# Counting marks of a graph filter: the running addition on GpSimd instead of VectorE

### What is the reference?

```python
filt = tanh(adj * adj) * (adj > 0)            # 8192 x 8192
vals, idx = top_k(filt, 350)                  # per row
new_adj = the kept values in place, else 0
h2 = tanh(x @ W_proj + b_proj)                # x: 8192 x 128
feat = relu(new_adj @ (h2 @ W_gcn) + b_gcn)
return layernorm(x + feat)                    # over the last axis
```

### What does the change do?

GpSimd now adds each pair's marks to `marks`; VectorE only writes the marks, in turns into two halves of `pair_mark`. GpSimd computes a block's deviations between two of these additions. A block's fold moves from tile 1 to tile 3 of the next block and works inside `marks` (no `marks_half`). The rows are scaled in place in `y_sb` (no `norm_sb`), so the next block's rows are written once they have been stored.

```diff
-        pair_mark = sb("pair_mark", [P, 2, 2 * IB], BF16)
+
+        pair_mark = sb("pair_mark", [P, 2, 2, 2 * IB], BF16)
         marks = sb("marks", [P, 2, 2 * IB], BF16)
-        marks_half = sb("marks_half", [P, 2, IB], BF16)
...
-        norm_sb = sb("norm_sb", [P, GROUPS, D], F32)
...
+        def additions(b, t):
+
+            return ADDS * b + t // 2 - 1
+
...
+        AT_STATISTICS = 7
+        AT_FOLD = 3
...
+        def add_up(pool, b, t):
+            if additions(b, t) > 0:
+                pool.wait_ge(added_up, additions(b, t))
+            nc.gpsimd.tensor_tensor(marks[:, :, :], marks[:, :, :], pair_mark[:, additions(b, t) % 2],
+                                    ALU.add).then_inc(added_up, 1)
...
-            with pool.Fori(0, EPILOGUES) as b:
-                statistics(pool, b, b, GROUPS)
+            for b in range(NIB):
+                for t in range(3, NT, 2):
+                    pool.wait_ge(paired, b * NT + t + 1)
+                    add_up(pool, b, t)
+                    if b > 0 and t == AT_STATISTICS:
+                        statistics(pool, b - 1, b - 1, GROUPS)
...
             def normalise(e, target, groups):
                 act.wait_ge(shift_ready, e + 1)
-                if not starts(e):
-                    act.wait_ge(stored, 16 * e)
                 for k in range(groups):
-                    last = nc.scalar.activation(norm_sb[:, k, :], y_sb[:, k, :], ACT.Identity,
+                    last = nc.scalar.activation(y_sb[:, k, :], y_sb[:, k, :], ACT.Identity,
                                                 bias=shift[:, k:k + 1], scale=rstd[:, k:k + 1])
                 last.then_inc(normed, 1)
                 act.wait_ge(normed, e + 1)
-                act.dma_start(target, norm_sb[:, 0:groups, :]).then_inc(stored, 16)
+                act.dma_start(target, y_sb[:, 0:groups, :]).then_inc(stored, 16)
...
             def count_pair(b, t):
...
                 s = t % R
-                n = b * PAIRS_OF_TILES + t // 2
                 tiles = ring[:, s - 1:s + 1, :, :].rearrange("p s (h c) i -> p s h (c i)", h=2)
-                target = marks if t == 1 else pair_mark
+                target = marks if t == 1 else pair_mark[:, additions(b, t) % 2]
                 dve.wait_ge(filtered, b * NT + t + 1)
                 if t == 1 and b > 0:
                     dve.wait_ge(block_folded, 2 * b)
-                elif t > 3:
-                    dve.wait_ge(added_up, ADDS * b + t // 2 - 1)
-                elif t == 3 and b > 0:
-                    dve.wait_ge(added_up, ADDS * b)
+                elif additions(b, t) > 1:
+
+                    dve.wait_ge(added_up, additions(b, t) - 1)
                 nc.vector.scalar_tensor_tensor(out=target[:, :, :], in0=tiles[:, :, 0, :], scalar=-1.0,
                                                in1=tiles[:, :, 1, :], op0=ALU.mult, op1=ALU.is_lt).then_inc(paired, 2)
-                if t == 1:
-                    return
-                dve.wait_ge(paired, 2 * (n + 1))
-                nc.vector.tensor_tensor(marks[:, :, :], marks[:, :, :], pair_mark[:, :, :], ALU.add).then_inc(added_up, 1)
...
                 if not starts(e):
-                    dve.wait_ge(normed, e)
+
+                    dve.wait_ge(stored, 16 * e)
...
+                    if t == AT_FOLD and not first:
+                        fold_marks(b - 1)
                     counting = t - FOLD_LAG
                     if counting > 0 and counting % 2:
                         count_pair(b, counting)
                     elif counting == -1 and not first:
                         count_pair(b - 1, NT - 1)
-                        fold_marks(b - 1)
```

More of the change, by code:

```diff
@@ L295, in _ @@
             sp.wait_ge(piece_normed, 1)
-            sp.dma_start(out_rows[NIB - 1, :, k0:k0 + ks, :], norm_sb[:, k0:k0 + ks, :]).then_inc(last_stored, 16)
+            sp.dma_start(out_rows[NIB - 1, :, k0:k0 + ks, :], y_sb[:, k0:k0 + ks, :]).then_inc(last_stored, 16)
             with sp.If(chosen > 0):
@@ L420, in _ @@
                 nc.scalar.copy(aggT[:, k0 * P:(k0 + ks) * P], piece_accumulator(n)).then_inc(piece_copied, 1)
-            act.wait_ge(stored, 16 * EPILOGUES)
             for n, (k0, ks) in enumerate(PIECES[:LAST]):
@@ L428, in _ @@
                 act.wait_ge(piece_scaled, n + 1)
-                act.dma_start(out_rows[last_b, :, k0:k0 + ks, :], norm_sb[:, k0:k0 + ks, :]).then_inc(
+                act.dma_start(out_rows[last_b, :, k0:k0 + ks, :], y_sb[:, k0:k0 + ks, :]).then_inc(
                     piece_stored, 16)
@@ L484, in count_pair @@
                     dve.wait_ge(block_folded, 2 * b)
-                elif t > 3:
-                    dve.wait_ge(added_up, ADDS * b + t // 2 - 1)
-                elif t == 3 and b > 0:
-                    dve.wait_ge(added_up, ADDS * b)
+                elif additions(b, t) > 1:
+                    dve.wait_ge(added_up, additions(b, t) - 1)
                 nc.vector.scalar_tensor_tensor(out=target[:, :, :], in0=tiles[:, :, 0, :], scalar=-1.0,
                                                in1=tiles[:, :, 1, :], op0=ALU.mult, op1=ALU.is_lt).then_inc(paired, 2)
-                if t == 1:
-                    return
-                dve.wait_ge(paired, 2 * (n + 1))
-                nc.vector.tensor_tensor(marks[:, :, :], marks[:, :, :], pair_mark[:, :, :], ALU.add).then_inc(added_up, 1)
             def fold_marks(b):
                 dve.wait_ge(added_up, ADDS * (b + 1))
-                nc.vector.tensor_tensor(marks_half[:, :, :].rearrange("p s i -> p (s i)"), marks[:, 0, :],
-                                        marks[:, 1, :], ALU.add).then_inc(block_folded, 1)
+                nc.vector.tensor_tensor(marks[:, 0, :], marks[:, 0, :], marks[:, 1, :],
+                                        ALU.add).then_inc(block_folded, 1)
                 dve.wait_ge(block_folded, 2 * b + 1)
@@ L502, in fold_marks @@
                     dve.wait_ge(counted, b)
-                nc.vector.tensor_tensor(marks_sum[:, :], marks_half[:, 0, :], marks_half[:, 1, :],
+                nc.vector.tensor_tensor(marks_sum[:, :], marks[:, 0, 0:IB], marks[:, 0, IB:2 * IB],
                                         ALU.add).then_inc(block_folded, 1)
@@ L571, in _ @@
             dve.wait_ge(x_loaded, 16 * NIB)
-            dve.wait_ge(normed, EPILOGUES)
+            dve.wait_ge(stored, 16 * EPILOGUES)
             for n, (k0, ks) in enumerate(PIECES):
@@ L606, in _ @@
                                            op0=ALU.add, op1=ALU.mult).then_inc(last_step, 1)
-            dve.wait_ge(stored, 16 * EPILOGUES)
             dve.wait_ge(last_step, 5)
             for k in range(k0, k0 + ks):
-                last = nc.vector.tensor_scalar(norm_sb[:, k, :], y_sb[:, k, :], moments[:, k, 0:1],
+                last = nc.vector.tensor_scalar(y_sb[:, k, :], y_sb[:, k, :], moments[:, k, 0:1],
                                                rstd[:, k:k + 1], ALU.subtract, ALU.mult)
@@ L614, in _ @@
             with dve.If(chosen > 0):
-                dve.wait_ge(piece_scaled, LAST)
+                dve.wait_ge(piece_stored, 16 * LAST)
+                dve.wait_ge(last_stored, 16)
                 BITS = 30
@@ L669, in _ @@
                     add_and_measure(EPILOGUES + r, 1, NIB + r + 1)
-                    dve.wait_ge(normed, EPILOGUES + r + 1)
+                    dve.wait_ge(stored, 16 * (EPILOGUES + r + 1))
         @block.tensor
```

### What did one profiled run look like?

One profiled execution on the slowest core, in us unless ns is written; L12 is line 12 of the kernel. 1 busy time (PEld: TensorE's weight loads), 2 busy tenths in 40 slices (PEclk: granted clock), 3 DMA queues, 4 the chain that ended last, 5 costly groups with the idle time before them and its releaser, 6 DMA issues.

```text
span 937.3 us, 6402 instructions
## 1 busy us (share of the span) xinstructions
PE 916.8 (98%) x2499; PEld 447.1 (48%) x2499; DVE 841.9 (90%) x443; ACT 813.9 (87%) x318; POOL 188.0 (20%) x92
## 2 busy tenths in 40 slices
PE   7899999999999999999999999999999999999995
PEld 4454444444444444444444444444444444566663
DVE  4799999999999999989999899989999899997953
ACT  4798979989898998979899798997989799897961
POOL 0000000073001900037000650008200090002802
PEclk9999999999999999999999999999999999999998
DMA  8999988879877898878988789887988779887400
GB/s 340 418 426 405 355 315 299 322 282 327 322 299 278 313 347 300 322 276 310 346 296 311 283 319 331 313 293 281 341 310 320 293 279 353 309 302 287 150 23 25
DMA packets 38881, 281.73 MB, mean 301 GB/s; under 512 B 2752, under 2 KB 19648, under 8 KB 22720
## 3 DMA queue, kind: packets, MB, share of 16 engines
q1 hardware_dynamic: 30192, 276.77, 79.3%
q10 hardware_dynamic: 8656, 4.52, 1.7%
HBM read 277.09 MB, written 4.19 MB: 300 GB/s over the span
## 4 chain that ended last, share of the span: by engine, by line
PE 95%; DMA 2%; SPq 1%; ACT 1%; DVE 1%; POOL 1%; issue 0%; DVEq 0%; POOLq 0%
PE accT L705 81%; PE accT L714 9%; PE last_acc L714 3%; DMA ring<-adj_tiles 2%; PE turned L743 1%; PE accT L680 0%; SPq L254 0%; ACT ring L369 0%; ACT ring L366 0%; PE turned L680 0%; SPq L251 0%; DVE ring L472 0%; POOL rstd L227 0%; PE counts L736 0%; PE turned L761 0%
## 5 line engine op out<-in xcount | busy, mean ns | idle before, releaser
L705 PE MATMUL accT<-ring,hid 128*128 128x512 f32 x1792 | 775.7, 594 | 4.3 <-ACT ring L369 4.3
L705 PEld LDWEIGHTS accT<-ring,hid 128*128 128x128 f32 x1792 | 340.1, 191 | 425.1 <-issue 424.3
L369 ACT ACTIVATE ring<-ring 128x4096 f32<-128x4096 f32 x126 | 452.1, 3615 | 4.3 <-DVE ring L460 1.6
L366 ACT ACTIVATE ring<-ring 128x4096 f32<-128x4096 f32 x88 | 317.8, 3611 | 81.8 <-DVE ring L472 78.5
L489 DVE SCALAR_TENSOR_TENSOR pair_mark<-ring 128x4096 bf16<-128x4096 f32 x56 | 247.6, 4421 | 39.2 <-issue 29.2
L472 DVE TENSOR_SCALAR ring<-ring 128x4096 f32<-128x4096 f32 x88 | 198.5, 2284 | 9.5 <-DMA ring<-adj_tiles 9.5
L460 DVE SCALAR_TENSOR_TENSOR ring<-ring 128x4096 f32<-128x4096 f32 (+1 forms) x46 | 176.9, 3862 | 2.1 <-DMA ring<-adj_tiles 2.0
L241 POOL TENSOR_TENSOR neg_mean<-moments,pool_const 128x8 f32<-128x8 f32 x7 | 15.1, 2155 | 700.6 <-DVE moments L527 700.6
L494 DVE TENSOR_TENSOR marks<-marks,pair_mark 128x4096 bf16<-128x4096 bf16 x56 | 128.4, 2292 | 1.9
L714 PE MATMUL accT<-ring,hid 128*128 128x512 f32 (+1 forms) x256 | 93.0, 487 | 0.0
L714 PEld LDWEIGHTS accT<-ring,hid 128*128 128x128 f32 x256 | 48.2, 190 | 34.2 <-issue 31.1
(11 more groups left out here) (54 smaller groups left out, 202.5 us busy)
## 6 DMA issues: line engine op xcount, KB each, us to landing
ring<-adj_tiles SPq DMA_DIRECT2D x126, 2048.0 KB, 7.8
ring<-adj_tiles SPq DMA_DIRECT2D x8, 512.0 KB, 8.5
x_sb<-x SPq DMA_DIRECT2D x8, 512.0 KB, 9.0
hid<-xT_tiles SPq DMA_DIRECT2D x15, 256.0 KB, 19.2
out<-norm_sb ACTq DMA_DIRECT2D x7, 512.0 KB, 8.8
hid<-xT_tiles ACTq DMA_DIRECT2D x1, 256.0 KB, 3.1
out<-norm_sb ACTq DMA_DIRECT2D x1, 256.0 KB, 3.4
out<-norm_sb ACTq DMA_DIRECT2D x1, 128.0 KB, 1.9
```

Source lines behind the costliest of these rows:

```text
L366: nc.scalar.activation(ring[:, t % R, :, :], ring[:, t % R, :, :], ACT.Square).then_inc(act_squared, 1)
L369: nc.scalar.activation(ring[:, t % R, :, :], ring[:, t % R, :, :], ACT.Tanh).then_inc(filtered, 1)
L705: last = nc.tensor.matmul(accT[:, parity, a, :], hid[:, t, c * D:(c + 1) * D], ring[:, t % R, c, a * BANK:(a + 1) * BANK], start=(t == 0 a ...
```

### How fast was the old version?

| | before |
|---|---|
| time, median of 3 | 939.53 us (939.47 to 940.66) |
| the profiled execution: time / span | 939.17 us / 937.3 us |
| TensorE matmul busy | 916.8 us (98%) |
| VectorE busy | 841.9 us (90%) |
| ScalarE busy | 813.9 us (87%) |
| GpSimd busy | 188.0 us (20%), 92 operations |
| mean HBM traffic | 300 GB/s |

### Did it help?

The kernel now needs 25.7% more time.

The changed kernel takes 1180.92 us (median of 4 runs, 1180.29 to 1182.25) against 939.5 us (median of 4) before: a ratio of 1.2569, 95% interval 1.2547 to 1.259, slower by a quarter.

The account below looks back on a forecast made before the run. TensorE was taken to bound the kernel before; with turn-taking, VectorE's 713.5 us plus 56 additions (248 to 493 us) plus 50 us idle gave 1011 to 1256 us. It predicted 1235 us, range 937 to 1285.

Parts of the forecast that it names:

- TensorE bounds the kernel before: Between 290 and 410 us TensorE is busy for all 120.00 us, so taking 128.4 us off VectorE saves nothing by itself.
- The tiny GpSimd operations that end with a VectorE operation: In the steady part, 0.20 us operations last 4.26 or 2.13 us; read as both engines taking turns at something shared.
- a large addition will hold VectorE in its turn: Each 128x4096 addition on GpSimd was expected to hold VectorE back for its whole length, 4.4 to 8.8 us.
- TensorE then waited for filtered tiles: In the main loop, TensorE was expected to wait for filtered tiles if VectorE and GpSimd take turns; no size given.
- The sum: Span if the engines take turns: VectorE's 713.5 us, plus 56 additions, plus some 50 us idle; 1011 to 1256 us.
- upper case: Additions at 8.8 us each: 713.5 + 493 + 50 = 1256 us, with the upper end of the addition's length held likelier.
- upper bound: A GpSimd addition of 128x4096 at twice VectorE's 4.42 us two-input float32 pass, 8.8 us.
- The idle time: VectorE's idle time left in the span, some 50 of 95.4 us, mostly at start and end.
- All of VectorE's steady operations were counted as held: The turn-taking sum added all 713.5 us of VectorE's remaining work to the 56 GpSimd additions.
- The 0.20 us of a tiny GpSimd operation: Length of a tiny GpSimd operation taken as its time when VectorE is quiet, against 4.26 or 2.13 us in the steady part.
- Scaling in place and the later fold: Changes to the rows in `y_sb` and to when a block's marks are folded; expected to cost nothing that shows.

### Why the time rose, and where the prediction was right and wrong

**The main cause.** VectorE and GpSimd take turns, and the turn lasts for a whole instruction. An addition of 128x4096 marks on GpSimd takes 7.9 us, and for that long it stops VectorE's clips, squares and comparisons, against the 2.29 us that VectorE needed to add by itself. VectorE loses 408.1 us to 56 additions (7.29 us each, by the totals) and saves 128.4 us; its busy time goes from 841.9 to 1121.6 us, and it becomes the bound. With the additions put back on VectorE, and the scaling in place and the later fold kept, the kernel took 938.63 us, as before. With additions of half the length VectorE lost 194.3 us and the kernel took 967.57 us; with additions of 64 columns it lost 5.4 us and the kernel took 937.54 us, all waits unchanged. With VectorE's clips in a slower form that GpSimd does not stop, the kernel took 1104.73 us instead of 1180.92 us, although VectorE had some 187 us more to do. Which operations are held points to a path into SBUF as the thing shared: those that read two tiles there are held, one that reads PSUM and one operand in SBUF is not (1.21 us beside an addition and 1.22 us before). In the Trainium skill, the page "SBUF — State Buffer", section "Who interferes with whom", states this rule: GpSimd shares a pair of SBUF ports with VectorE operations that read two inputs in SBUF (against a GpSimd operation that reads SBUF) or run in a two-port mode; whichever has the pair keeps it for the whole instruction, and the other fully blocks. The traces here agree, from both sides: 4.3 us of waiting for GpSimd behind a square, 7.75 us for VectorE behind an addition. By that rule the clip of 2.29 us would be in a two-port mode; the runs show only that it is held.

**TensorE bounds the kernel before, so work taken off VectorE saves nothing by itself.** Right. When the additions were cut to 64 columns, VectorE's busy time fell to 718.9 us and the kernel took 937.54 us, beside 937.85 us for the kernel before.

**The tiny GpSimd operations that end with a VectorE operation mean turn-taking, and a large addition will hold VectorE in its turn.** Right, and it was the step that the rest hung on. Those rows showed only GpSimd waiting; that VectorE waits too was inferred, and a clip that takes 2.29 us alone and 10.04 us beside an addition shows it. TensorE then waited for filtered tiles, as was foretold: 145.5 us in the main loop, where it had waited 4.3 us.

**The sum.** Its form held, VectorE's own work plus 56 additions plus what idle time is left: 713.5 + 408.1 + 57.6 = 1179.2 us, the span. Here 408.1 us is the measured busy time less 713.5 us; counted instead group by group, VectorE's clips, comparisons, squares and residual additions grew by 410 us. The prediction put 493 us for the additions and 50 us of idle time in its upper case, 1256 us, and named 1235 us. The term that was mis-sized is the addition: it was taken at twice VectorE's 4.42 us for a two-input pass in float32, 8.8 us, and it is 7.9 us, of which VectorE lost 7.29 us on average. No row before the change had a large GpSimd operation, so that the true length lay near the upper bound was partly luck: it is 3.4 times what VectorE needed for the same addition (2.29 us). The mean is below the length mostly because an addition that starts beside an operation that it doesn't hold runs for free that long (each of the seven that started beside the 1.21 us operation on PSUM cost VectorE 6.6 us), and because at the end VectorE had little to do beside the last two additions: it stood idle for 3.9 and 8.0 us there instead. The Trainium skill, page "GPSIMD Engine Reference", section "Performance versus the Vector engine", has 4497 ns for a float32 addition of 2048 elements per partition. The half-length bf16 addition took 4.04 us at its shortest here, a little less than that. The idle time was guessed as 50 us and was 57.6 us.

**All of VectorE's steady operations were counted as held.** This was too broad. An operation with one input in SBUF and one in PSUM was not held, nor was a clip that also writes its sum. In this kernel it changed the time little, as nearly everything in the steady part is of the held kinds: the seven free starts saved about 1.3 us each. The trace before had a hint of it at its end. The 0.20 us of a tiny GpSimd operation was read as its time when VectorE is quiet, but VectorE was not quiet: from 928.61 to 929.10 us it ran layer-norm statistics, which read one tile, and a GpSimd operation that started at 928.86 still took 0.20 us. That pointed at the kind of VectorE operation, and not at VectorE being busy, as what decides.

**Scaling in place and the later fold cost nothing.** Right: 0.9998 of the time before, interval 0.9988 to 1.0009, with them alone.

### What carries over to other kernels?

Before moving work from VectorE to GpSimd, add up both engines' times for the stretch, with GpSimd's own duration for the moved work: where VectorE runs operations with two inputs in SBUF, or fast one-input ones like the clip here, the sum of the two must fit into the time that the bounding engine leaves, not each engine's share alone. Here VectorE could have borne about 3.0 us of holding for each addition (937.3 less 713.5 less 58, over 56, an estimate); half-length additions held it for 3.47 us and cost 30 us, whole ones for 7.29 us. A GpSimd operation that is far longer than its like elsewhere in the trace (4.26 or 2.13 us beside 0.20 us here), and ends together with a VectorE operation, is the sign to look for in the profile. And idle time on an engine that isn't the bound is not worth buying: with the additions cut to 64 columns VectorE was idle for a quarter of the span and the time was that of the kernel before.

### What did the runs show of the hardware that was not expected?

- Making an operation slower can speed up a kernel. The clip at 2.29 us is held by GpSimd and holds it; the form that also writes a sum takes 4.41 us plus 0.08 us for reading the accumulator and does neither. With 88 of them the changed kernel was 76 us faster, and still 167 us slower than the kernel before.
- A waiting addition gets its turn at the next boundary between VectorE operations. In the changed kernel an addition lasts 7.905 us at the least, 9.942 us at the median (one clip of waiting) and 12.071 us at the most (one square of waiting); none of the 56 waited for two VectorE operations, though VectorE was busy for 148.22 of 150 us.
- TensorE's granted clock fell with its idle time, from 1.00 in the steady part before to 0.93 between 500 and 650 us after, so for part of the time it was at the lower of its two levels (1.2 and 2.4 GHz), in a stretch where it kept stopping to wait for filtered tiles. The matmuls of that group took 826.8 us in place of 775.7 us. That this cost little is an inference: VectorE had 1.8 us of idle time in those 150 us.
